# In tiles of 128 rows the first layer moves the weights over the rows and the result is turned; the next rows are normalised early and the activation comes ahead of the weight casts

## The edit

For a tile of 128 rows the transposed rows become the stationary operand and W1 moves: 12 matmuls of 512 columns in place of 48 of 128 columns. The Gelu result has rows on partitions then, so TensorE turns it in eight 128x128 transposes, and the casts to high and low parts read the turned values from PSUM. In the step of such a tile the order on each engine is new: TensorE puts the second half of the previous tile's second layer behind the first layer and between the transposes; ScalarE does both Gelus ahead of the W1 cast and the hidden casts after it; VectorE normalises the next tile's rows early and makes W1's low part last. The rows g have three buffers instead of two, so their load waits for an older tile. In the step after it, the whole second layer of the 128-row tile comes behind the row transposes.

```diff
@@ -1172,7 +1174,7 @@
         A.close()
 
 
-        g_sb = [sb(f"g{i}", [P, 2, ROW], f32) for i in range(2)]
+        g_sb = [sb(f"g{i}", [P, 2, ROW], f32) for i in range(NG)]
         xe = sb("xe", [P, 2, H], f32)
         gelu_0 = sb("gelu_0", [P, 1], f32)
         xeT_h = sb("xeT_h", [P, HC, TT], f32r)
@@ -1204,11 +1206,16 @@
         def unit_of(z, a, u):
             return z[a.h][:, unit(a, u).start:unit(a, u).stop, 0:a.w]
 
+        def turned_hidden(u):
+
+            return HB[2 + u][:].rearrange("p (f n) -> p f n", n=HT)
+
         def turned(a):
             return X[0][:].rearrange("p (c n) -> p c n", c=HC)[:, :, 0:a.w]
 
         HB = [bank[n] for n in ("S0", "S1", "T0", "T1")]
-        (w1_in, w2_in), (g_in, osc) = w_in, ([s[f"{n}{i}"] for i in range(2)] for n in ("g_in", "osc"))
+        (w1_in, w2_in), osc = w_in, [s[f"osc{i}"] for i in range(2)]
+        g_in = [s[f"g_in{i}"] for i in range(NG)]
 
         with nc.Block() as blk:
 
@@ -1223,10 +1230,10 @@
                     load_weights(sp, 1, a)
 
                 def load_rows(a):
-                    wait(sp, s["o_ready"], a.v_before)
+                    wait(sp, s["o_ready"], Tile(a.k - NG + 1).v0 if a.k >= NG else 0)
                     r = sp.value_load(tab[0:1, 0, a.k:a.k + 1], min_val=0, max_val=BINS - a.w)
-                    sp.dma_start(g_sb[a.h][:, 0:a.n], bins[bass.ds(r, a.w), :].rearrange("(n p) c -> p n c", p=P))\
-                      .then_inc(g_in[a.h], 16)
+                    sp.dma_start(g_sb[a.k % NG][:, 0:a.n], bins[bass.ds(r, a.w), :].rearrange("(n p) c -> p n c", p=P))\
+                      .then_inc(g_in[a.k % NG], 16)
 
                 tiles = [Tile(k) for k in range(NT)]
                 load_rows(tiles[0])
@@ -1284,8 +1291,13 @@
                     act.activation(h_f[u][:], HB[u][:], ACT.Gelu).then_inc(s["gelu_done"], 1)
                     if u == 0:
                         wait(act, s["y_done"], a.v_before)
-                    act.wait_ge(s["gelu_done"], a.u0 + u + 1)
-                    act.copy(unit_of(h_h, a, u), h_f[u][:].rearrange("p (f n) -> p f n", n=a.w)).then_inc(s["h_hi"], 1)
+                    if a.n == 2:
+                        act.wait_ge(s["gelu_done"], a.u0 + u + 1)
+                        act.copy(unit_of(h_h, a, u), h_f[u][:].rearrange("p (f n) -> p f n", n=a.w)).then_inc(s["h_hi"], 1)
+
+                def hidden_high(a, u):
+                    act.wait_ge(s["hT_done"], 2 * a.singles + u + 1)
+                    act.copy(unit_of(h_h, a, u), turned_hidden(u)).then_inc(s["h_hi"], 1)
 
                 def step(w, a, b):
                     if a is None and w is not None:
@@ -1294,9 +1306,15 @@
                     if a is not None:
                         rows_high(a)
                         w2_high(a)
+                    if a is not None and a.n == 1:
+                        for u in range(a.nu):
+                            hidden(a, u)
                     if w is not None:
                         w1_high(w)
-                    if a is not None:
+                    if a is not None and a.n == 1:
+                        for u in range(a.nu):
+                            hidden_high(a, u)
+                    if a is not None and a.n == 2:
                         for u in range(a.nu):
                             hidden(a, u)
 
@@ -1316,17 +1334,18 @@
                        .then_inc(s["w2_ready"], 1)
 
                 def normalize(a):
-                    dve.wait_ge(g_in[a.h], 16 * (a.m + 1))
+                    dve.wait_ge(g_in[a.k % NG], 16 * (a.k // NG + 1))
                     wait(dve, s["xeT_done"], a.k)
-                    g = g_sb[a.h]
+                    g = g_sb[a.k % NG]
                     for t in range(a.n):
                         dve.tensor_scalar(xe[:, t, :], g[:, t, 0:H], g[:, t, C_MEAN:C_MEAN + 1],
                                           g[:, t, C_RSTD:C_RSTD + 1], ALU.subtract, ALU.mult).then_inc(s["xe_ready"], 1)
 
                 def hidden_low(a, u):
                     dve.wait_ge(s["h_hi"], a.u0 + u + 1)
-                    dve.tensor_tensor(unit_of(h_l, a, u), h_f[u][:].rearrange("p (f n) -> p f n", n=a.w),
-                                      unit_of(h_h, a, u).bitcast(f32), ALU.subtract).then_inc(s["h_ready"], 1)
+                    z = turned_hidden(u) if a.n == 1 else h_f[u][:].rearrange("p (f n) -> p f n", n=a.w)
+                    dve.tensor_tensor(unit_of(h_l, a, u), z, unit_of(h_h, a, u).bitcast(f32), ALU.subtract)\
+                       .then_inc(s["h_ready"], 1)
 
                 def rows_low(a):
                     dve.wait_ge(s["xeT_hi"], a.k + 1)
@@ -1334,7 +1353,7 @@
                        .then_inc(s["xeT_ready"], 1)
 
                 def output(b, t):
-                    g = g_sb[b.h]
+                    g = g_sb[b.k % NG]
                     if t == 0:
                         wait(dve, osc[b.h], 16 * b.s0)
                         dve.tensor_copy(o_idx[b.h][:, 0:b.n], g[:, 0:b.n, C_ID])
@@ -1347,6 +1366,16 @@
                         rows_low(a)
                     if b is not None:
                         output(b, 0)
+                    if a is not None and a.n == 1:
+                        if w is not None:
+                            normalize(w)
+                        w2_low(a)
+                        hidden_low(a, 0)
+                        hidden_low(a, 1)
+                        output(b, 1)
+                        if w is not None:
+                            w1_low(w)
+                        return
                     if a is not None:
                         w2_low(a)
                     if b is not None and b.n == 2:
@@ -1381,6 +1410,8 @@
                         pe.wait_ge(s["xeT_ready"], a.k + 1)
                         pe.wait_ge(s["w1_ready"], w1_count(a))
                     wait(pe, s["gelu_done"], a.bank_free(u))
+                    if a.k and tile_halves(a.k - 1) == 1 and u >= 2:
+                        pe.wait_ge(s["h_ready"], Tile(a.k - 1).u0 + u - 1)
                     for f in unit(a, u):
                         z = slice(f * P, (f + 1) * P)
                         o = (f - unit(a, u).start) * a.w
@@ -1390,9 +1421,29 @@
                             mm = pe.matmul(HB[u][:, o:o + a.w], l, r, start=(n == 0), stop=(n == len(terms) - 1))
                     mm.then_inc(s["l1_done"], 1)
 
+                def first_layer_rows(a, u):
+
+                    if u == 0:
+                        pe.wait_ge(s["xeT_ready"], a.k + 1)
+                        pe.wait_ge(s["w1_ready"], w1_count(a))
+                    wait(pe, s["gelu_done"], a.bank_free(u))
+                    z = slice(u * F // 2, (u + 1) * F // 2)
+                    terms = [(xx[:, c, 0:HT], w[:, c, z]) for c in range(HC) for w, xx in
+                             ((w1_h[a.h], xeT_h), (w1_l[a.h], xeT_h), (w1_h[a.h], xeT_l))]
+                    for n, (l, r) in enumerate(terms):
+                        mm = pe.matmul(HB[u][:], l, r, start=(n == 0), stop=(n == len(terms) - 1))
+                    mm.then_inc(s["l1_done"], 1)
+
+                def turn_hidden(a, u):
+                    pe.wait_ge(s["gelu_done"], max(a.u0 + u + 1, a.bank_free(2 + u)))
+                    for f in range(FC // 2):
+                        mm = pe.transpose(turned_hidden(u)[:, f, :], h_f[u][:, f * P:(f + 1) * P], identf[:])
+                    mm.then_inc(s["hT_done"], 1)
+
                 def second_layer(b, t, chunks):
+                    if chunks[0] == 0:
+                        wait(pe, s["o_ready"], b.v0 if t or b.k == 0 or tile_halves(b.k - 1) == 1 else b.v0 - 1)
                     if t == 0 and chunks[0] == 0:
-                        wait(pe, s["o_ready"], b.v0)
                         pe.wait_ge(s["w2_ready"], b.k + 1)
                     z = slice(t * P, (t + 1) * P)
                     each = FC // b.nu
@@ -1405,9 +1456,24 @@
                     if chunks[-1] == FC - 1:
                         mm.then_inc(s["y_done"], 1)
 
+                def step_single(a, b):
+                    second_layer(b, 0, range(0, FC - 3))
+                    turn(a)
+                    second_layer(b, 0, range(FC - 3, FC))
+                    for u in range(2):
+                        first_layer_rows(a, u)
+                    second_layer(b, 1, range(0, 4))
+                    turn_hidden(a, 0)
+                    second_layer(b, 1, range(4, 6))
+                    turn_hidden(a, 1)
+                    second_layer(b, 1, range(6, FC))
+
                 def step(w, a, b):
-                    lead = 0 if b is None else FC - 2 if b.n == 2 else 2
-                    if b is not None:
+                    if a is not None and a.n == 1:
+                        step_single(a, b)
+                        return
+                    lead = 0 if b is None or b.n == 1 else FC - 2
+                    if lead:
                         second_layer(b, 0, range(0, lead))
                     if a is not None:
```

(6 more changed lines are left out.)

## What the kernel has to compute

```python
x = x + tanh(g_xattn) * attention(layernorm(x), ctx, ctx, mask, ...)   # 4 x 1024 rows of 256
# mixture of experts: E = 8, H = 256, FFN = 1024
n = layernorm(x).reshape(-1, 256)
route = sigmoid(n @ Wr + br)
max_prob, max_ind = max(route, axis=1), argmax(route, axis=1)
for e in range(8):
    out = out + (max_ind == e) * (gelu(n @ W1[e]) @ W2[e])
x = x + tanh(g_ffn) * out * max_prob
```

## The kernel as it stood

| | |
|---|---|
| time before, median of 3 | 536.14 us (536.09 to 537.65) |
| profiled execution, its own time | 536.53 us |
| span of its trace | 534.7 us |
| busy in the span | PE 86%, VectorE 73%, ScalarE 57%, GpSimd 34% |
| granted TensorE clock, 290 to 500 us | 1.00 |
| busy from 400 to 450 us (50 us) | PE 49.70, VectorE 39.02, ScalarE 38.54 us |
| from 450 to 500 us | PE 49.86, VectorE 38.27, ScalarE 35.94 us |
| ScalarE cast of 1 MB of weights to its high part, mean | 1.91 us |
| ScalarE Gelu of 128x512, and cast of its result, mean | 0.60 and 0.62 us |
| VectorE subtraction for a hidden unit of 128x512 | 0.69 us |
| VectorE output of 128 rows | 0.48 us |

### Its profile

How to read it: one execution, slowest core, us unless ns; L and a number is a source line. 1 busy time by engine, 2 the same in 40 slices (tenths; PEclk the granted TensorE clock), 3 DMA queues, 4 the chain that set the end, 5 groups by cost and what they waited for, 6 DMA issues and landing times.

```text
span 534.7 us, 9197 instructions
## 1 busy us (share of the span) xinstructions
PE 457.3 (86%) x3314; PEld 362.9 (68%) x3314; DVE 392.7 (73%) x704; ACT 306.5 (57%) x471; POOL 183.5 (34%) x193
## 2 busy tenths in 40 slices
PE   4778989898989897641189999999999999999993
PEld 3443454454545453331089999999999999999993
DVE  3755788897978788758457787777867788777761
ACT  3436547464646543301367776887768777687760
POOL 6590242627354644416002313124131243212411
PEclk9979999999989999866589999999999999999997
DMA  6463030121220202111686766777578775776400
GB/s 179 124 212 109 2 98 1 53 87 57 83 91 1 79 2 80 40 39 70 203 310 222 248 201 213 262 247 246 178 230 273 230 232 182 245 258 223 130 21 21
DMA packets 56334, 77.30 MB, mean 145 GB/s; under 512 B 9163, under 2 KB 47180, under 8 KB 56289
## 3 DMA queue, kind: packets, MB, share of 16 engines
q1 hardware_dynamic: 52272, 65.51, 38.3%
q0 software_dynamic: 4016, 11.20, 6.0%
HBM read 65.50 MB, written 11.77 MB: 145 GB/s over the span
## 4 chain that ended last, share of the span: by engine, by line
PE 43%; DMA 2%; DVE 2%; ACT 2%; issue 1%; SPq 1%; POOL 0%; POOLq 0%
PE O L1403 19%; PE S L1390 15%; PE T L1390 8%; DMA g<-bins 2%; DVE h_l L1328 1%; PE X L1376 1%; ACT h_h L1288 1%; ACT h_f L1284 1%; DVE w_l L1310 0%; POOL out L1253 0%; DVE xe L1323 0%; SPq L284 0%; SPq L1227 0%; SPq L283 0%; DVE o L1342 0%
## 5 line engine op out<-in xcount | busy, mean ns | idle before, releaser
L1253 POOL DMA_INDIRECT out<-o,o_idx x39 | 64.8, 1662 | 210.3 <-DVE o L1342 174.3
L1403 PE MATMUL O<-w_h,h_h 128*128 128x256 f32 x312 | 91.8, 294 | 2.7 <-DVE h_l L1328 2.3
L1403 PE MATMUL O<-w_h,h_l 128*128 128x256 f32 x312 | 88.2, 283 | 0.0
L1403 PE MATMUL O<-w_l,h_h 128*128 128x256 f32 x312 | 88.2, 283 | 0.0
L1390 PE MATMUL S<-xeT_h,w_h 128*128 128x256 f32 (+1 forms) x240 | 67.8, 283 | 2.1 <-DVE xeT_l L1333 2.1
L1390 PE MATMUL S<-xeT_l,w_h 128*128 128x256 f32 (+1 forms) x240 | 68.1, 284 | 0.0
L1390 PE MATMUL S<-xeT_h,w_l 128*128 128x256 f32 (+1 forms) x240 | 68.0, 283 | 0.0
L1328 DVE TENSOR_TENSOR h_l<-h_f,h_h 128x512 fp32r<-128x512 f32 x78 | 51.9, 689 | 21.5 <-ACT h_h L1288 21.5
L1315 DVE TENSOR_TENSOR w_l<-w_raw,w_h 128x2048 fp32r<-128x2048 f32 x23 | 52.7, 2290 | 16.1 <-ACT w_h L1275 16.1
L1403 PEld LDWEIGHTS O<-w_h,h_h 128*128 128x128 f32 x312 | 59.4, 190 | 5.3 <-DVE h_l L1328 2.9
L1403 PEld LDWEIGHTS O<-w_l,h_h 128*128 128x128 f32 x312 | 59.6, 191 | 0.0
(11 more groups left out here) (193 smaller groups left out, 1030.3 us busy)
## 6 DMA issues: line engine op xcount, KB each, us to landing
w_raw<-W SPq DMA_DIRECT2D x46, 1024.0 KB, 7.0
g<-bins SPq DMA_DIRECT2D x16, 260.0 KB, 2.8
xt<-x SPq DMA_DIRECT2D x8, 512.0 KB, 4.8
pay<-x SPq DMA_DIRECT2D x8, 512.0 KB, 3.5
bins<-padding POOLq DMA_DIRECT2D x2, 1170.0 KB, 8.2
mi<-mask SPq DMA_DIRECT2D x8, 128.0 KB, 4.9
miT<-maskT SPq DMA_DIRECT2D x8, 128.0 KB, 2.7
g<-bins SPq DMA_DIRECT2D x7, 130.0 KB, 2.1
```

The source lines that it names most:

```text
L1253: pool.indirect_dma_start(out=out_rows, out_offset=bass.IndirectOffsetOnAxis(ap=o_idx[b.h][:, t:t + 1], axis=0), in_=o_sb[b.h][:, t, :], i ...
L1403: mm = pe.matmul(O[t][:, 0:H], hh[b.h][:, f, z], ww[b.h][:, f, :], start=(f == 0 and n == 0), stop=(f == FC - 1 and n == 2))
```

## On the chip

The edit cost 4.2% of the run time.

The changed kernel takes 558.53 us (556.3 to 559.18, four runs) against 536.12 us (533.88 to 537.65): ratio 1.0416, 95% interval 1.0384 to 1.0448. The forecast was 531.5 us, 527.5 to 535.5.

What follows compares the result with a forecast made beforehand. It took the tiles to be bound by TensorE, busy 99.56 of 100 us. A gain of 5 to 7 us, less 1 to 2 us for later weight loads, took 4.6 off 536.1: 531.5 us, range 527.5 to 535.5.

Steps and rivals of the forecast that it cites:

- TensorE's own saving: First layer of 128-row tiles: twelve matmuls 2.6 to 2.9 us against 5.31, transposes 0.9 to 1.0; 11 us less work in all.
- The chain behind W1's low part: 128-row step: VectorE through near 14.0 us (before about 15.0), TensorE waits about 1 us; 5 to 7 us gained in all.
- land some 6 us into the step, where VectorE has slack: Next tile's rows, issued right behind 2 MB of weights instead of 9 us later, land without making VectorE wait.
- the way to the other side: Early normalising first on VectorE, rows 3 us late: 2 to 3 us longer in seven tiles, about 545 us; slower 0.07.
- the later start of the weight loads: Weight loads waiting for W1's low part start 3 us later, which may cost up to 0.5 us a tile.

## Afterwards

### Why the prediction was wrong

The main cause: in the changed kernel the rows of the next tile are asked for early but are issued behind 2 MB of weights on the same queue. They land 7.3 to 8.3 us after issue. VectorE waits 52.9 us in all for them (7 us of it before the first tile, as in the kernel before), with W2's and the hidden low parts standing behind. TensorE runs dry, and after most of the longer gaps its clock stands at half for a while. With the rows' load moved ahead of the weight loads, and nothing else changed, the kernel took 525.87 us instead of 558.53, and 1.8% less than the kernel before.

**TensorE's own saving was right.** I put twelve wide matmuls at 2.6 to 2.9 us; they take 2.85 us, against 5.31 us for 48 narrow ones, at a pitch of 0.23 us. With the eight transposes I expected 11 us less work in all; with the rows ahead of the weights TensorE is busy for 445.5 us, against 457.3 us before.

**The chain behind W1's low part was right in kind, for a kernel whose rows come in time.** From the end of the first layer ahead of a 128-row tile's to the start of the one behind it, I expected 14.0 us instead of 15.0, with a stall of about 1 us, and a gain of 5 to 7 us in all. With the rows ahead it is 13.75 us instead of 15.05, the stall is 0.57 us and the gain 8.3 us in medians; by the ratio, 1.8% of 534.21 or 9.7 us.

**The step that failed: the next rows "land some 6 us into the step, where VectorE has slack".** In the changed kernel the previous first layer ends at 397.60 us, and the prediction counts its times from there. ScalarE kept to it: the first hidden cast ended at about 406.7 us, which is 9.1 us against the 9.0 I had. The rows landed at 406.2 us, which is 8.6 us and not 6. Normalising and W2's low part (0.65 and 2.20 us) stand between the landing and the hidden low parts, so the rows were free of cost only up to 6.2 us. They came 2.4 us too late for that: of VectorE's wait of 4.86 us about half was slack, the hidden low parts began at 409.1 us, and TensorE stood idle for 2.01 us. The rows were issued 0.8 us into the step, so the forecast gave them 5.2 us, behind two weight loads of a kind that took 7.0 us to land in the kernel before; they took 7.8 us.

I had named this as the way to the other side (rows 3 us late, 2 to 3 us lost in each of seven tiles, 545 us) and gave all slower outcomes 0.07. Its size was about right for the step of the 128-row tile itself. From the start of one first layer to the start of the next, that step takes 11.5 to 13.6 us in the changed kernel and 10.65 us with the rows ahead; over seven tiles the difference is 13.0 us. Moving normalising behind W2's low part took nearly all of it away (10.6 to 10.8 us a step), with 550.28 us for the kernel.

**The step that was missed: the second wait.** I counted the later start of the weight loads at up to 0.5 us a tile and the rows behind them at nothing. The late weights alone do not make the kernel slow: with the rows ahead of them they start 13.8 us after the end of the previous first layer, against 10.4 us before, and the kernel is faster than before. But in the changed kernel the rows are issued behind them: at 416.00 us, landed at 423.38, another 2.32 us of VectorE and 1.53 us of TensorE in the step after the 128-row tile. That step takes 14.0 to 16.3 us from first layer to first layer in six of the seven cases, against 12.05 us with the rows ahead. This is 20.4 us in all, the larger share. With normalising moved behind W2's low part it is 22.9 us, as the second wait grew to 3.42 us when the first was taken out.

**Not in the sum: the clock.** After seven of ten idle gaps of 1.2 to 2.1 us the granted clock stood at half (1.2 of 2.4 GHz) for about 3.4 us each. In one such stretch the 30 matmuls from 424.77 to 429.97 us took 5.20 us where 0.12 us each makes 3.6. The whole is read from TensorE's busy time for the same 3118 matmuls: 458.0 us in the changed kernel and 445.5 us with the rows ahead. So about 12.5 us of the 32.3 us between the two traces (557.3 and 525.0 us) are longer busy time, and the rest is idle time. Seven stretches at half clock, in each of which about 1.5 us of work is lost, make some 10 of the 12.5 us (an estimate from the pitches of 0.21 and 0.12 us). The clock's share is part of the 13.0 and 20.4 us above, and no run has the waits without it. The length of a gap does not settle it: gaps of 1.58 and 1.74 us were followed by the full clock and one of 1.41 us by half; with normalising behind W2's low part, three of six gaps of 2.2 to 3.1 us were followed by the full clock. In the run with the rows ahead, whose gaps are 0.57 us, the clock is 1.00 from 285 to 485 us. The Trainium skill, page "TensorE: Matmul & The Clock Gate", section "HAM oscillation — how this bites in real kernels", describes a loop in which TensorE waits some 3 to 5 us for a transfer and restarts at the lower clock. The trace agrees in part: after the gap of 1.53 us the matmuls were slow from the first, after that of 2.01 us the clock fell only 1.3 us after the restart, and all these gaps are shorter than 3 us.

**Early normalising loses by itself when its rows queue behind the weights.** Put alone on the kernel before, with its load behind the weights, it gave 572.58 us; three buffers and the earlier load without it gave 534.99 us, no difference.

Why a small load takes 7 us: the rows (260 or 130 KB) landed in 2.1 to 2.8 us when issued 6 to 9 us behind the weights, in 7.3 to 8.3 us right behind them, and the 260 KB ones in 2.7 us when issued ahead. The Trainium skill, page "DMA: Bandwidth & Descriptors", section "Queues, rings and completion order", says that descriptors on each DMA engine are consumed in ring order. The three landings agree with it: the load pays for what was queued ahead of it.

### What to carry to other kernels

Before an operation is moved forward on an in-order engine, set its input's landing time against the new place, both counted from the same moment, and count everything behind it as late by the same wait, less the slack that was there. Then ask what starts later for it, and what stands in the queue behind that. A small transfer that is needed early goes ahead of the large ones that are needed late. Idle gaps on TensorE can cost more than their length: here seven of ten gaps of 1.2 to 2.1 us were followed by some 3.4 us at half clock, in which about 1.5 us of work is lost (an estimate from the pitches of 0.21 and 0.12 us).

### What was not expected of the hardware

- After the gap that ended at 409.90 us the clock fell about 1.3 us after TensorE had begun to work again: matmuls kept a pitch of 0.12 us until 411.17, and had 0.21 us from then until 414.56. After the gap that ended at 423.94 us they were slow from 424.77 until 428.10. After a gap of 1.74 us that ended at 350.91 us the clock stayed at 1.00.
- A load of 260 KB took 2.7 us or 7.3 us to land, by its place against 2 MB on the same queue.
- The first layer with 128 moving columns had a pitch of 0.11 us, with 256 columns 0.12 us and with 512 columns 0.23 us: below 256 columns almost nothing was saved.
